# One selective-scan kernel: rows of C spread over the partitions by DMA through DRAM, a second PSUM bank for the expert masks, the kept residual in DRAM

### Which function is being tuned?

```python
x = x + conv3x3(ln_c(x)) + bias
t = tokens(x);  t = t + moe(ln_t(t), hidden=128)        # every expert on every token, weighed by its mask
# the selective scan: 56*32 sequences of length 56, 128 inner channels d, 16 states s
dt  = softplus(dt_in @ W_dt.T + b_dt)                   # Bm, Cm: 16 rows each, the same for all d
dA  = exp(dt[..., None] * A);  dBu = (dt * xc)[..., None] * Bm[:, :, None, :]
def step(h, inp):
    dA_t, dBu_t, C_t = inp
    h = dA_t * h + dBu_t
    return h, einsum('bds,bs->bd', h, C_t)
y   = (scan(step) + xc * D_skip) * silu(z)
out = y @ W_out.T;  out = out * rsqrt(mean(out**2) + 1e-6) * ln_w;  x = out + x
t = tokens(x);  t = ln_t(t) + moe(ln_t(t), hidden=64)
```

### What does the change do?

Three things change. First, the rows of C are no longer spread by PE: ACT copies B's and C's 32 rows from PSUM to `rest`, SyncE stores the 16 rows of C in DRAM once a chunk, and for every two ticks a DMA reads two of them back, each repeated for all 128 partitions, into one of four slots of `rows_b` in SBUF; the product of L1059 takes its second operand from there. The PSUM bank of C becomes a second bank for masks, one for each half (`wh`); a mask is made half a tick earlier and waits only for the multiply before the last. Third, the residual kept for the end of the scan goes to DRAM and comes back into x3 by DMA, in place of an ACT copy into the tile xm; to make room, the experts' hidden tiles go from 16 to 12 slots. The jobs of SyncE, till now all at the start of the body, are put by tick.

```diff
 FACTOR_LEAD = 0.00510582561
 PARTS = 3
 PROWS = PARTS * WH * E
-HBANKS, HSLOTS, NST = 2, 16, 4
+HBANKS, HSLOTS, NST = 2, 12, 4
+GS, CSLOTS, CPARTS = 2, 4, 1
 WT_TILES = [(0, 5), (5, 5), (10, 4)]
 ROUTE_STEPS = 5
...
         put(p + 8, st, "pre_split", k)
         put(p + 9, st, "pre_mid", k)
         put(p + 10, st, "pre_parts", k)
+        put(p + 8, st, "rows_out", k)
         for f in range(len(FACTORS)):
             put(p + 8 + f, st, "pre_log", k, f)
         put(p + 12, st, "pre_dt", k)
...
         for s in range(S // 2):
             put(p + 14 + s // 4, st, "decay", k, s)
             put(S * k + 3 + s // 4, "M", "decay", k, S // 2 + s)
+
+    for g in range(TICKS_N // GS):
+        tick = GS * (g - 1)
+        put(tick % TICKS_N, "M" if g else "F", "rows_in", g)
+    put(0, "F", "load_x")
+    put(0, "B", "residual_in")
+    put(10, "M", "residual_out")
+    put(TICKS_N - 1, "B", "store")
 
     def norm(tag, stage, *ticks_):
         for n, tick in enumerate(ticks_):
...
         for u, (st, *pair) in enumerate(todo):
             for wh in range(WH):
                 half = 2 * tick + 3 + S * (WH * u + wh) // (WH * n)
-                put_half(half, st, "expert_mask", *pair, wh)
+                put_half(max(half - 1, 2 * tick + 3), st, "expert_mask", *pair, wh)
                 put_half(half + 1, st, "expert_weigh", *pair, wh)
             put_half(half + 2, st, "expert_out", *pair)
             if pair[-1] == last[tag]:
...
         bc = sb("bc", [128, 2, WIDE], BF16)
 
 
-        pB, pC = pb("pB"), pb("pC")
+        rows_b = sb("rows_b", [128, CSLOTS, GS * CPARTS * WIDE])
+        rows_d = nc.dram_tensor("rows_d", (NCH, S * CPARTS * WIDE), F32, kind="Internal").ap()
+        residual_d = nc.dram_tensor("residual_d", (TILE, JJ * WH * C), F32, kind="Internal").ap()
+
+        pB = pb("pB")
         pH = [pb(f"pH{n}") for n in range(HBANKS)]
-        pW, pY = pb("pW"), pb("pY")
+        pW, pY = [pb(f"pW{n}") for n in range(WH)], pb("pY")
         pM = [pb(f"pM{n}") for n in range(2)]
 
 
         for n in range(JP * WH):
             sem(f"x_loaded{n}", 16)
-            sem(f"stored{n}", 16)
+        sem("stored", 16 * JP * WH)
         for t in "ctmb":
             for n in ("sum", "mean", "centred", "squared", "var", "log", "rstd", "normed"):
                 sem(f"{t}_{n}")
         for n in ("var", "log", "rstd", "scaled"):
             sem(f"r_{n}")
-        for n in ("residual_added", "residual_ready", "kept", "xh_added"):
+        for n in ("residual_added", "residual_ready", "xh_added"):
             sem(n)
+        sem("kept", 16)
+        sem("residual_back", 16)
+        sem("rows_copied", NCH)
+        sem("rows_stored", 16 * CPARTS * NCH)
+        for n in range(CSLOTS):
+            sem(f"rows_loaded{n}", 16 * TICKS_N // (GS * CSLOTS))
         for n in ("cstack_act", "cstack_dve", "mstack_act", "mstack_dve"):
             sem(n, NG // 2)
         for n in ("conv_ready", "conv_copied", "x1_done"):
...
             def tokens(a, image, jp, wh):
                 return a[image].rearrange("h (wh jj jp) c -> jp wh h jj c", wh=WH, jp=JP)[jp, wh]
 
-            def part(body):
-                if "F" in body.stages:
-
-                    a = body.image["F"]
-                    sp.wait_ge(*nth("x1_done", a - 1, NG))
-                    for n in range(JP * WH):
-                        jp, wh = divmod(n, WH)
-                        sp.dma_start(xin[jp * H:jp * H + H, :, wh, :],
-                                     tokens(x, a, jp, wh)).then_inc(sems[f"x_loaded{n}"], 16)
+            def load_x(body, a):
+                sp.wait_ge(*nth("x1_done", a - 1, NG))
+                for n in range(JP * WH):
+                    jp, wh = divmod(n, WH)
+                    sp.dma_start(xin[jp * H:jp * H + H, :, wh, :], tokens(x, a, jp, wh)).then_inc(sems[f"x_loaded{n}"], 16)
+
+            def store(body, a):
+                sp.wait_ge(*nth("y_added_b", a, NG))
+                for n in range(JP * WH):
+                    jp, wh = divmod(n, WH)
+                    sp.dma_start(tokens(out, a, jp, wh), x3[jp * H:jp * H + H, :, wh, :]).then_inc(sems["stored"], 16)
+
+            def residual_in(body, a):
+
+                sp.wait_ge(*nth("stored", a - 1, 16 * JP * WH))
+                sp.dma_start(flat(x3), residual_d).then_inc(sems["residual_back"], 16)
+
+            def residual_out(body, a):
+
                 if "B" in body.stages:
-                    a = body.image["B"]
-                    sp.wait_ge(*nth("y_added_b", a, NG))
-                    for n in range(JP * WH):
-                        jp, wh = divmod(n, WH)
-                        sp.dma_start(tokens(out, a, jp, wh),
-                                     x3[jp * H:jp * H + H, :, wh, :]).then_inc(sems[f"stored{n}"], 16)
-
-            iterations(sp, part)
-            for n in range(JP * WH):
-                sp.wait_ge(*nth(f"stored{n}", IMAGES - 1, 16))
+                    sp.wait_ge(*nth("residual_added", a - 1))
+                else:
+                    sp.wait_ge(*nth("residual_ready", a))
+                sp.dma_start(residual_d, flat(x12)).then_inc(sems["kept"], 16)
+
+            def rows_out(body, a, k):
+
+                n = cols(k)[-1]
+                sp.wait_ge(*nth("rows_copied", a, k + 1))
+                dst = rows_d[k, 0:S * CPARTS * n].rearrange("(s p n) -> p s n", p=CPARTS, n=n)
+                for p in range(CPARTS):
+                    r = S * (2 - CPARTS + p)
+                    sp.dma_start(dst[p], rest[r:r + S, :n]).then_inc(sems["rows_stored"], 16)
+
+            def rows_in(body, a, g):
+
+                k, s = divmod(g * GS, S)
+                m = GS * CPARTS * cols(k)[-1]
+                if s == 0:
+                    sp.wait_ge(*nth("rows_stored", a, 16 * CPARTS * (k + 1)))
+                else:
+                    ahead = 1 if s + GS == S else 0
+                    sp.wait_ge(*nth("g_done", a, GS * (g + ahead - CSLOTS + 1)))
+                src = rows_d[k:k + 1, s // GS * m:(s // GS + 1) * m].broadcast_to([128, m])
+                sp.dma_start(rows_b[:, g % CSLOTS, 0:m], src).then_inc(sems[f"rows_loaded{g % CSLOTS}"], 16)
+
+            parts = dict(load_x=load_x, store=store, residual_in=residual_in, residual_out=residual_out,
+                         rows_out=rows_out, rows_in=rows_in)
+            iterations(sp, lambda body: run_jobs(body, parts))
+            sp.wait_ge(*nth("stored", IMAGES - 1, 16 * JP * WH))
 
 
         @block.gpsimd
...
                 pool.wait_ge(*nth("out_copied", a, NCH))
                 pool.wait_ge(*nth("r_rstd", a))
-                for n in range(JP * WH):
-                    pool.wait_ge(*nth(f"stored{n}", a - 1, 16))
-                TT(rows(x3), rows(xh["b"]), each(stat["r"][:, 2, :]), ALU.mult).then_inc(sems["r_scaled"], 1)
+                TT(rows(xh["b"]), rows(xh["b"]), each(stat["r"][:, 2, :]), ALU.mult).then_inc(sems["r_scaled"], 1)
                 pool.wait_ge(*nth("r_scaled", a))
-                pool.wait_ge(*nth("kept", a))
-                TT(flat(x3), flat(x3), flat(xm), ALU.add).then_inc(sems["residual_added"], 1)
+                pool.wait_ge(*nth("residual_back", a, 16))
+                TT(flat(x3), flat(x3), flat(xh["b"]), ALU.add).then_inc(sems["residual_added"], 1)
 
             def ln_add(body, a):
...
                 use(LOGS)
                 n = cols(k)[-1]
                 bank = shared(body, "pre_projbc", k)
-                act.wait_ge(*nth("C_ready", a, S * (k - 1)))
+                act.wait_ge(*nth("rows_stored", a, 16 * k))
+                go(rest[0:2 * S, :n], bank[0:2 * S, :n], ACT.Copy).then_inc(sems["rows_copied"], 1)
+                act.wait_ge(*nth("B_ready", a, S * (k - 1)))
                 go(bc[:, k % 2, :n], bank[:, :n], ACT.Copy).then_inc(sems["bc_hi"], 1)
                 bank = shared(body, "pre_projdt", k)
                 act.wait_ge(*nth("dtx_done", a, k))
...
                 j0, n = GROUPS[j]
                 bank = shared(body, "conv_t", j)
-                dve.wait_ge(*nth("kept", a - 1))
+                dve.wait_ge(*nth("kept", a - 1, 16))
                 dve.tensor_tensor(x12[:, j0:j0 + n, :, :].rearrange("p j a c -> p (j a c)"), bank[0:TILE, :n * WH * C],
                                   xin[:, j0:j0 + n, :, :].rearrange("p j a c -> p (j a c)"),
                                   ALU.add).then_inc(sems["x1_done"], 1)
...
                 slot = WH * (body.use[("unit", t, j, e)][1] % (HSLOTS // WH)) + wh
                 dve.wait_ge(*upto("gelu_done", WH * u + wh + 1))
                 dve.wait_ge(*upto("w_ready", WH * u + wh + 1))
-                dve.tensor_tensor(hid[:, slot, :n], hid[:, slot, :n], pW[:, :n], ALU.mult).then_inc(sems["weighed"], 1)
+                dve.tensor_tensor(hid[:, slot, :n], hid[:, slot, :n], pW[wh][:, :n], ALU.mult).then_inc(sems["weighed"], 1)
 
             def y_t(body, a, t, j):
...
             def pre_split(body, a, k):
 
                 n = cols(k)[-1]
```

(29 more changed lines are left out.)

### What did one profiled run look like?

One profiled execution on the slowest core, in us unless ns is written; L12 is line 12 of the kernel. 1 busy time (PEld: TensorE's weight loads), 2 busy tenths in 40 slices (PEclk: granted clock), 3 DMA queues, 4 the chain that ended last, 5 costly groups with the idle time before them and its releaser, 6 DMA issues.

```text
span 15867.2 us, 174657 instructions
## 1 busy us (share of the span) xinstructions
PE 10196.6 (64%) x37575; PEld 3906.5 (25%) x37575; DVE 13029.2 (82%) x20284; ACT 8220.3 (52%) x15156; POOL 8824.1 (56%) x5792
## 2 busy tenths in 40 slices
PE   5666666666666666666666666666666666666665
PEld 1222222222222222222222222222222222222222
DVE  4888888888888888888888888888888888888886
ACT  3555545555455555555554555545555555555453
POOL 2655555555565555555555655556555555555564
PEclk7777777777777777777777777777777777777776
DMA  0000000000000000000000000000000000000000
GB/s 10 1 1 5 5 5 5 5 1 5 5 5 5 1 5 5 5 5 2 4 5 5 5 5 1 5 5 5 5 1 5 5 5 5 1 5 5 5 3 5
DMA packets 216621, 66.61 MB, mean 4 GB/s; under 512 B 214160, under 2 KB 215360, under 8 KB 215360
## 3 DMA queue, kind: packets, MB, share of 16 engines
q1 hardware_dynamic: 215360, 52.98, 1.8%
HBM read 27.27 MB, written 25.69 MB: 3 GB/s over the span
## 4 chain that ended last, share of the span: by engine, by line
PE 36%; DVE 33%; issue 16%; ACT 5%; POOL 3%; DVEq 1%; ACTq 0%; POOLq 0%; SPq 0%; DMA 0%
DVE state L1079 8%; PE pH L1217 7%; PE pY L1249 7%; DVE state L1074 6%; DVE hid L1017 4%; PE pC L1293 3%; PE pB L1293 3%; PE pM L1284 3%; PE pY L1171 2%; ACT hid L724 2%; PE pW L1231 2%; DVE state L1059 2%; PE pM L1190 2%; POOL ysum L599 1%; DVE ysum L1089 1%
## 5 line engine op out<-in xcount | busy, mean ns | idle before, releaser
L599 POOL TENSOR_TENSOR ysum<-ysum,state 128x448 f32<-128x448 f32 (+1 forms) x3584 | 5363.1, 1496 | 4728.3 <-DVE state L1059 4698.4
L1079 DVE TENSOR_TENSOR_SCAN state<-dA,state 128x448 f32<-128x448 f32 (+1 forms) x4096 | 4707.6, 1149 | 3.4
L1074 DVE TENSOR_TENSOR state<-dtx,pB 128x448 f32<-128x448 f32 (+1 forms) x4096 | 2268.5, 554 | 1014.7 <-PE pB L1293 987.8
L1017 DVE TENSOR_TENSOR hid<-hid,pW 128x448 f32<-128x448 f32 (+1 forms) x3072 | 1693.7, 551 | 1393.2 <-PE pW L1231 759.7
L796 ACT ACTIVATE dA<-dt,A 128x440 f32<-128x440 f32 (+1 forms) x4096 | 2155.3, 604 | 1009.5 <-POOL dt L580 1007.3
L1293 PE MATMUL pB<-bc,pickm 128*128 128x448 bf16 (+1 forms) x4096 | 1662.6, 406 | 1509.7 <-DVE state L1074 1349.9
L1059 DVE TENSOR_TENSOR state<-state,pC 128x448 f32<-128x448 f32 (+1 forms) x4096 | 2270.3, 554 | 1.2
L724 ACT ACTIVATE hid<-pH,hbias_f 128x336 f32<-128x336 f32 (+1 forms) x2048 | 1089.1, 583 | 1453.4 <-PE pH L1217 1448.9
L1293 PE MATMUL pC<-bc,pickm 128*128 128x448 bf16 (+1 forms) x4096 | 1673.6, 409 | 144.4 <-DVE state L1059 100.6
L1231 PE MATMUL pW<-wT_f,pick 128*128 128x336 bf16 (+1 forms) x2048 | 780.8, 381 | 930.3 <-DVE hid L1017 871.1
L1217 PE MATMUL pH<-dual_f,win_f 64*128 64x448 f32 (+1 forms) x4096 | 1156.5, 647 | 210.0 <-ACT hid L724 208.9
(11 more groups left out here) (201 smaller groups left out, 16296.7 us busy)
## 6 DMA issues: line engine op xcount, KB each, us to landing
xin<-in_x_dram SPq DMA_DIRECT2D x128, 196.0 KB
out_dram<-x SPq DMA_DIRECT2D x128, 196.0 KB
win_f<-in_L_ffn_W_dram SPq DMA_DIRECT2D x2, 256.0 KB
win_b<-in_L_ffn_w_dram SPq DMA_DIRECT2D x2, 128.0 KB
wout_f<-in_L_ffn_W_dram SPq DMA_DIRECT2D x1, 256.0 KB
cw<-in_L_conv_kernel_dram SPq DMA_DIRECT2D x3, 48.0 KB
wout_b<-in_L_ffn_w_dram SPq DMA_DIRECT2D x2, 64.0 KB
ex<-in_L_ffn_b_dram SPq DMA_DIRECT2D x6, 2.0 KB
```

The costliest lines, as they stand in the source:

```text
L599: TT(ysum[:, k % 2, :n], before, state[:, t % NST, :n], ALU.add).then_inc(sems["acc_done"], 1)
L1017: dve.tensor_tensor(hid[:, slot, :n], hid[:, slot, :n], pW[:, :n], ALU.mult).then_inc(sems["weighed"], 1)
L1074: dve.tensor_tensor(st, dtx[:, k % 2, :n], pB[:, :n], ALU.mult).then_inc(sems["dBu_done"], 1)
L1079: dve.tensor_tensor_scan(out=st, data0=dA[:, s, :n], data1=st, initial=0.0, op0=ALU.mult, op1=ALU.add).then_inc(sems["scan_done"], 1)
```

### How long did it take before?

| | before |
|---|---|
| time, median of 3 (range) | 15875.32 us (15868.07 to 15885.06) |
| the profiled execution: its own time, its span | 15868.98 us, 15867.2 us |
| DVE busy | 13029.2 us (82%) |
| PE busy, PEld busy | 10196.6 us (64%), 3906.5 us (25%) |
| POOL busy | 8824.1 us (56%) |
| ACT busy | 8220.3 us (52%) |
| chain that ended last | PE 36%, DVE 33%, issue 16%, ACT 5%, POOL 3% |
| mean granted TensorE clock | 0.747 of full |
| DMA queue for data | 52.98 MB, 1.8% of 16 engines |

### Did it help?

The kernel now needs 2.2% more time.

The kernel became slower: 16222.38 us, median of 4 runs (16209.46 to 16233.18), against 15871.69 us before (15866.77 to 15885.06). The ratio is 1.0219, 95% interval 1.0202 to 1.0237; 351 us more.

A forecast was written before the change was run, and what follows sets the result against it. VectorE was taken to bound the kernel (DVE busy 82%), together with hand-overs to TensorE. The sum was 15875 - 1200 (waits back) + 930 (held products) = about 15,600 us, range 15,000 to 16,300 us.

The forecast's parts named there:

- 1200 us back from DVE's waits for PE: DVE's waits before B's row (1014.7 us) and the mask (1393.2 us): half of 2408 us returns, about 1200 us.
- 930 us for a product with two SBUF operands: Product reading C from SBUF: a third of 4096 products held by POOL, 0.68 us each, costing 930 us.
- a third of the products held: Product beside POOL: only a third of 4096 held, as POOL's addition mostly falls behind the scan, under PSUM-reading multiplies.
- Its price of 0.68 us: Loss per product meeting POOL: two-SBUF multiplies averaged 1180 ns, those with a PSUM operand 496 ns.
- 1673.6 us less in PE's queue as relief: PE's queue: 4096 matmuls for C, 1673.6 us, leave it, so B's row and the masks come sooner.
- The DMA was taken as free: DMA of C's rows for two ticks: several ticks of lead, so cost 0.
- 60% of the products held for 1670 us: Product meeting POOL: 60% held, 1670 us lost, only 1200 us back, ending near 16,350 us; chance of slower 0.38.

### Why was the prediction wrong?

The prediction was 15,600 us from 15,875 us: 1200 us back from DVE's waits for PE, less 930 us for a product with two SBUF operands. The kernel ended at 16,222 us, within the stated range of 15,000 to 16,300 us but on the other side of the kernel before.

- **The main cause of the slowdown is the product's operand.** Read from SBUF in place of PSUM, the product is held when it starts while a POOL operation is running. It took 752 ns against 554, 812 us more in 4096 products. With the masks' part undone and only the operand changed, the kernel took 16,537 us against 16,076 without C's matmul on PE, and 16,460 against 15,964 with it: 461 and 496 us. The prediction had this mechanism and its direction right, and sized it at 930 us, a third of the products held by 0.68 us each, and counted it in full as kernel time. In the timeline from 7000 to 9000 us about a quarter were held (124 of 510), by 0.78 us each; over the whole kernel that made 812 us of DVE time and under 500 us at the end. The scan and the wait for B's row, which follow on DVE, gave the rest back. Its price of 0.68 us had weak ground: it came from two-SBUF multiplies of 336 columns (1180 ns), while those of 448 columns in the same line of the kernel before took 625 ns on average. That it came out near is in part luck.
- **The step that failed is the 1200 us back.** The prediction took half of the 2408 us that DVE stood for B's row and for masks, because C's matmuls left PE's queue and masks no longer waited for the multiply just before. In the trace the sum of the two waits went from 2408 to 2055 us (1583.5 + 471.3), 353 us. In kernel time the two parts together gave about 203 us: taking C's matmuls away cost 112 us, and the masks' part gained 315 us.
- **C's matmuls off PE gave nothing and cost some.** The prediction counted 1673.6 us less in PE's queue as relief. With the operand in PSUM both times, the kernel took 15,964 us with the matmul and 16,076 us without: 112 us more, and DVE's waits for B's row and masks together rose by 169 us (2451.1 to 2620.3). DVE had stood only 1.2 us for C, so no wait ended there. And PE was then granted less clock, 0.685 in place of 0.744, so that one of the experts' float32 output matmuls took 704 ns in place of 633, and these matmuls still stood ahead of masks and B's rows. With C's matmul cut to 64 columns, every wait kept, the clock was 0.690 and the time 16,113 us; with it done twice the clock was 0.773 and 1,630 us more PE work cost 59 us. The Trainium skill, "TensorE: Matmul & The Clock Gate", section "What's actually happening", says that the throttled state is TensorE's default and that activity releases it; the three granted clocks agree.
- **The masks' part of the change did gain**, 315 us: 16,222 us with it against 16,537 without. The wait for masks fell by 1054 us, but the idle time before the multiply by B's row grew by 694 us. A mask, an output and a row of B all come from one queue in fixed order; making the mask early moves the wait to the next thing that DVE needs from PE. This move is read from the traces' waits, and no kernel that puts B's row earlier was tried. The masks' part was measured only with the product's operand in SBUF; what it gives with the operand in PSUM stays open.
- **The DMA was taken as free, and it nearly was.** The loads landed in 3.5 to 3.8 us and the product waited 1.1 us in all. But a kernel with all DMA traffic, the residual in DRAM, ACT's extra copy and the smaller hidden buffer, with product, matmul and masks as before, took 15,964 us, 94 us more than before. Which of these costs it stays open.

From one kernel to the next: 94 us for traffic and copies, 112 for taking C's matmul away, 461 for the operand, less 315 for the masks, is 352 us; measured were 351 us between the two kernels. Such a chain of differences comes out by itself. The single shares depend on the order: the operand costs 496 us where C's matmul stays, and taking the matmul away then costs 77 us.

That the time lies within the range does not speak for the sum: about 1000 of the 1200 us did not come back, and the operand's smaller cost in kernel time (461 us for 930) made up for nearly half of that. Nor did the case hold that the prediction named for a slower kernel, 60% of the products held for 1670 us with the 1200 us still coming back.

### What carries over to other kernels?

Before an operand moves from PSUM to SBUF, count how many SBUF operands each VectorE instruction then has, and whether GpSimd is busy beside it: here the move took a multiply from 554 to 752 ns on average. Work taken off an engine counts only if somebody waited for it; look at the idle time ahead of its reader first (1.2 us here) before its busy time (1673.6 us). Where one in-order queue serves several waits, a wait shortened by reordering can be waited for again in part at the next hand-over (694 of 1054 us here), so the sum of the waits is the figure to forecast, not the first of them.

### What was not expected of the hardware?

Matmuls with no reader more than paid for themselves here: with C read from SBUF, the kernel that still did C's 4096 matmuls on PE, 1670.4 us of work that nothing read, took 16,460 us, and the one without them 16,537 us. PE works in short pieces between waits in these kernels. With the product's operand in PSUM, the mean granted clock went 0.685, 0.744, 0.773 with C's matmul absent, done once and done twice, and the times were 16,076, 15,964 and 16,024 us. Four output matmuls of the experts took 1.76 us in a stretch at 1.2 GHz and 0.97 us in one at 2.4 GHz.
